# A gated attention and feed-forward block on 8 cores: the last group's feed-forward by tiles, merged first loads, another layout of the fold units, and a new order

**Profile.** The page is one execution under the profiler, slowest core; times in us unless marked ns, Lnnn a source line. Parts: engine busy times, 40 slices in busy tenths (PEclk is TensorE's granted clock), DMA queues, the critical chain, the costliest instruction groups (busy, mean ns, idle before and its releaser), DMA issues.

```text
span 145.1 us, 3137 instructions; the slowest of 8 cores (144.0 to 145.1 us)
## 1 busy us (share of the span) xinstructions
PE 138.2 (95%) x1069; PEld 123.3 (85%) x1069; DVE 106.4 (73%) x279; ACT 114.5 (79%) x400; POOL 68.3 (47%) x76
## 2 busy tenths in 40 slices
PE   6998999999999999999999999999999999999960
PEld 2377989989989999999999999999999999996630
DVE  1547799999898859678887587697979564656651
ACT  1256498999999999999999968968984893697820
POOL 1204144995802998849307995526333370143000
PEclk9999999999999999999999999999999999999997
DMA  3949900004000000000000000000000000000112
GB/s 84 249 138 315 273 10 5 5 0 145 0 0 0 5 0 2 0 5 0 0 5 0 2 2 2 5 0 0 0 5 0 0 0 5 2 0 0 36 37 76
DMA packets 3296, 5.11 MB, mean 35 GB/s; under 512 B 624, under 2 KB 1776, under 8 KB 3280
## 3 DMA queue, kind: packets, MB, share of 16 engines
q1 hardware_dynamic: 2768, 4.24, 10.0%
q10 hardware_dynamic: 512, 0.66, 1.5%
HBM read 4.38 MB, written 0.52 MB: 34 GB/s over the span
## 4 chain that ended last, share of the span: by engine, by line
PE 93%; DVE 2%; issue 1%; POOL 1%; ACT 0%; POOLq 0%; DVEq 0%
PE bank L376 20%; PE bank L317 15%; PE bank L319 14%; PE bank L318 14%; PE bank L421 10%; PE bank L459 5%; PE bank L557 5%; PE bank L324 2%; PE bank L529 2%; PE bank L339 1%; PE bank L515 1%; PE bank L502 1%; PE bank L410 1%; DVE a_lo L1060 1%; PE bank L477 1%
## 5 line engine op out<-in xcount | busy, mean ns | idle before, releaser
L789 ACT ACTIVATE probs<-bank,neg_max 128x128 f32<-128x128 f32 x128 | 46.2, 403 | 3.3 <-DVE neg_max L1085 3.3
L1428 POOL TENSOR_TENSOR probs<-probs,rsum 128x512 f32<-128x512 f32 x32 | 33.0, 1042 | 31.2 <-DVE rsum L1092 31.1
L376 PE MATMUL bank<-kvT,tT 128*128 128x128 f32 x256 | 33.7, 275 | 0.0
L376 PEld LDWEIGHTS bank<-kvT,tT 128*128 128x128 f32 x256 | 31.9, 191 | 2.1 <-ACT probs L789 0.7
L789 ACT ACTIVATION_READ_ACCUMULATOR probs<-bank,neg_max 128x1 f32 x128 | 31.0, 243 | 0.0
L1102 DVE TENSOR_TENSOR pt_lo<-bank,pt_hi 128x512 fp32r<-128x512 f32 x30 | 19.9, 683 | 4.0 <-ACT pt_hi L796 4.0
L1085 DVE TENSOR_REDUCE neg_max<-bank 128x4 f32<-128x512 f32 x32 | 21.9, 684 | 0.6
L770 ACT ACTIVATE tT<-bank 128x512 f32<-128x512 f32 x29 | 18.4, 634 | 3.9 <-PE bank L319 3.6
L796 ACT ACTIVATE pt_hi<-bank 128x512 fp32r<-128x512 f32 x30 | 17.7, 623 | 4.3 <-PE bank L421 3.0
L1080 DVE TENSOR_TENSOR bank<-bank,mask_add 128x256 f32<-128x256 f32 x32 | 13.7, 427 | 9.2 <-PE bank L376 8.9
L317 PE MATMUL bank<-latT_hi,a_hi 128*128 128x256 f32 x64 | 19.7, 308 | 0.4 <-DVE a_lo L1060 0.4
(11 more groups left out here) (104 smaller groups left out, 268.4 us busy)
## 6 DMA issues: line engine op xcount, KB each, us to landing
w_qk<-wkT SPq DMA_DIRECT2D x2, 256.0 KB, 4.4
w_qk<-wqT ACTq DMA_DIRECT2D x2, 256.0 KB, 5.6
w_vo<-wvT SPq DMA_DIRECT2D x1, 512.0 KB, 5.5
w_vo<-wo SPq DMA_DIRECT2D x1, 512.0 KB, 6.5
raw<-kv_in SPq DMA_DIRECT2D x1, 512.0 KB, 8.3
x<-x_in SPq DMA_DIRECT2D x1, 512.0 KB, 3.8
out<-raw SPq DMA_DIRECT2D x3, 128.0 KB, 1.8
raw<-kv_in SPq DMA_DIRECT2D x1, 256.0 KB, 3.9
```

The costliest lines, as they stand in the source:

```text
L376: mm = pe.matmul(sc_bank[h][:, n * P:(n + 1) * P], tT[:, g % 2, k, 2 * c:2 * c + 2, :].rearrange("p h q -> p (h q)"), kvT[:, g % 2, k, :], ...
L789: mm = act.activation(probs[:, e, c, :], sc_bank[h][:, n * P:(n + 1) * P], ACT.Exp, bias=neg_max[:, e, c:c + 1], accum_out=sums[:, e, c:c ...
L1428: pool.tensor_tensor(v, v, rsum[:, s % 2, HB * h:HB * (h + 1)].unsqueeze(2).to_broadcast([P, HB, KV]), ALU.mult).then_inc(probs_done, 1)
```

**Starting point.**

| | us |
|---|---|
| median of 3 runs | 147.13 (146.87 to 147.41) |
| profiled execution, its own time | 146.89 |
| its span, slowest core | 145.1 (cores 144.0 to 145.1) |
| PE busy | 138.2 (95%) |
| ACT busy | 114.5 (79%) |
| DVE busy | 106.4 (73%) |
| POOL busy | 68.3 (47%) |
| chain of waits that ended last | PE 93%, DVE 2%, issue 1%, POOL 1% |

**Reference program.**

```python
# per batch element: x 64x128, ctx 64x128; 16 heads of 64
lat = layernorm(x, gl, bl); kv = concat(layernorm(ctx, gm, bm), lat)      # 128 keys
q, k, v = lat @ Wq, kv @ Wk, kv @ Wv
x = x + tanh(g_xattn) * softmax(q k^T / 8, masked) v @ Wo
p = layernorm(x) @ U1                      # 128 -> 32
h = gelu(p @ V1 + b1)                      # 32 -> 512
x = x + tanh(g_ffn) * (h @ U2 @ V2 + b2)   # 512 -> 32 -> 128
```

**Patch.** Four things are done together.

1. The last feed-forward group (256 rows) is worked as two tiles of 128 rows, i = 3 and 4: `r_product`, `h_half`, `gelu_chunk` and `s_product` now take a tile index. Tile 3 writes all four chunks of h to bank 0, tile 4 to bank 7, and the transposes of tile 4 use bank 1. There are 8 gelu instructions of 128 columns in place of 4 of 256 for that group.
2. The first loads: `raw` for group 0 is one transfer (before, two halves on two queues); wq and wk come together as two transfers of 512 KB, one on the ACT queue and one on the SP queue (before, four of 256 KB). SP no longer waits for them before it issues its next loads; mask and rows moved to the ACT queue.
3. A fold unit covers four heads in a row, so that `t_first(0)` and `t_first(1)` wait for unit 0 alone, and not for units 0 and 1. `a_fold(0)` stands ahead of the first transposes, and the dummy matmuls go from 18 + 3 to 15 + 2.
4. All engines' lists are written in another order, with the same work in them.

```diff
-            return tile[:, :, :].rearrange("p (c e) d -> p e c d", e=2)[:, n % 2, 4 * m:4 * m + 4, :]
+            return tile[:, 4 * n:4 * (n + 1), :]
...
-        XT_BANKS = [t_bank, t_bank, t_bank, y_bank, y_bank]
+        XT_BANKS = [t_bank, t_bank, t_bank, y_bank, bank[1]]
-        H_BANKS = [(bank[n], bank[n + 1]) for n in (2, 2, 2, 0)]
+        H_BANKS = [(bank[2], bank[3])] * 3 + [(bank[0],) * 2, (y_bank,) * 2]
...
-            sp.dma_start(raw[0:DH, 0:GB, :], kv_in[0, 0:DH, :, :]).then_inc(raw_in[0], 16)
-            for n in range(2):
-                pairs = slice(NC // 2 * n, NC // 2 * (n + 1))
-                sp.dma_start(w_qk[:, 1, pairs, :], wkT[n]).then_inc(wqk_in[n], 16)
-            sp.wait_ge(wqk_in[0], 32)
-            sp.dma_start(mask_u8[:, :, :].rearrange("p b f -> p (b f)"),
-                         mask.partition_broadcast(P)).then_inc(mask_in, 16)
-            sp.dma_start(row[:, :, :], rows).then_inc(rows_in, 16)
+            sp.dma_start(raw[:, 0:GB, :], kv_in[0]).then_inc(raw_in[0], 16)
+            sp.dma_start(col[:, :], cols).then_inc(cols_in, 16)
+            sp.dma_start(w_qk[:, :, NC // 2:NC, :], wqkT[1]).then_inc(wqk_in[1], 16)
...
-                if p % 4 == 0:
-                    pe.wait_ge(a_lo_done, p // 2 + 2)
+                if p % 2 == 0:
+                    pe.wait_ge(a_lo_done, p // 2 + 1)
...
-            keep_warm(18)
+            keep_warm(WARMING)
+            a_fold(0)
             kv_transposes(0)
-            a_fold(0)
+            keep_warm(2)
             a_fold(1)
-            keep_warm(3)
             t_first(0)
...
-            h_half(1, 0)
             x_transposes(2)
             x_transposes(3)
+            h_half(1, 0)
+            h_half(1, 1)
             s_product(0)
-            h_half(1, 1)
             r_product(2)
+            r_product(3)
+            ffn_out(0)
             x_transposes(4)
-            ffn_out(0)
-            r_product(3)
+            s_product(1)
             h_half(2, 0)
+            r_product(4)
             h_half(2, 1)
-            s_product(1)
             h_half(3, 0)
             h_half(3, 1)
             ffn_out(1)
+            h_half(4, 0)
+            h_half(4, 1)
             s_product(2)
             s_product(3)
             ffn_out(2)
+            s_product(4)
...
-            act.dma_start(raw[DH:P, 0:GB, :], kv_in[0, DH:P, :, :]).then_inc(raw_in[0], 16)
-            act.dma_start(col[:, :], cols).then_inc(cols_in, 16)
-            for n in range(2):
-                pairs = slice(NC // 2 * n, NC // 2 * (n + 1))
-                act.dma_start(w_qk[:, 0, pairs, :], wqT[n]).then_inc(wqk_in[n], 16)
+            act.dma_start(w_qk[:, :, 0:NC // 2, :], wqkT[0]).then_inc(wqk_in[0], 16)
+            act.dma_start(mask_u8[:, :, :].rearrange("p b f -> p (b f)"),
+                          mask.partition_broadcast(P)).then_inc(mask_in, 16)
+            act.dma_start(row[:, :, :], rows).then_inc(rows_in, 16)
             load_exp_table()
+            a_hi_part(0)
             latents(0)
-            a_hi_part(0)
             a_hi_part(1)
...
-            gelu_chunk(1, 0)
             xT_hi_part(2)
             xT_hi_part(3)
+            gelu_chunk(1, 0)
             gelu_chunk(1, 1)
             gelu_chunk(1, 2)
+            gelu_chunk(1, 3)
             r_hi_part(2)
+            r_hi_part(3)
             xT_hi_part(4)
-            gelu_chunk(1, 3)
-            r_hi_part(3)
             gelu_chunk(2, 0)
+            r_hi_part(4)
```

More of the change, by code:

```diff
@@ L30 @@
 MASKED = 3.0e38
-WARMING = 18
-KEPT_WARM = 3
+WARMING = 15
+KEPT_WARM = 2
 THIRDS = 3
@@ L175, in in_pair, with cols_of, r_cols, h_cols @@
             return min(i, NG - 1) % 2, slice(first, first + len(tiles_of(i)))
+        def cols_of(i):
+            t = in_pair(i)[1]
+            return slice(t.start * P, t.stop * P)
+        def r_cols(i):
+            return slice(GT + cols_of(i).start, GT + cols_of(i).stop)
+        def h_cols(i, c):
+            n = c % 2 if i < NG - 1 else c
+            width = len(tiles_of(i)) * P
+            return slice(n * width, (n + 1) * width)
         def by_head(bank):
@@ L478, in x_transposes, with r_product @@
                 mm.then_inc(xT_done, 1)
-            def r_product(g):
-                if g == 0:
+            def r_product(i):
+                if i == 0:
                     pe.wait_ge(ffn_lo_done, 2)
                     pe.wait_ge(x1_done, 2)
[L485 to L489, removed]
+                e, part = in_pair(i)[0], cols_of(i)
+                pe.wait_ge(xT_lo_done, i + 1)
+                split3(XT_BANKS[i][0:R3, r_cols(i)], u1_hi[:, :], u1_lo[:, :], xT_hi[:, e, part],
+                       xT_lo[:, e, part]).then_inc(r_done, 1)
@@ L491, in h_half @@
+            def h_half(i, n):
                 if n == 0:
-                    pe.wait_ge(r_lo_done, g + 1)
-                if g == 0:
+                    pe.wait_ge(r_lo_done, i + 1)
+                if i == 0:
                     pe.wait_ge(pT_lo_done, 2 * NB - 1 + n)
-                elif g == 3:
-                    pe.wait_ge(x1_done, NG + n)
-                else:
[L499 to L503, removed]
+                elif i < NG - 1:
+                    pe.wait_ge(gelu_done, FC * (i - 1) + 2 * (n + 1))
+                else:
+                    pe.wait_ge(x1_done, i + 1)
+                for c in (2 * n, 2 * n + 1):
+                    mm = pe.matmul(H_BANKS[i][n][:, h_cols(i, c)], v1_stack[:, c * P:(c + 1) * P],
+                                   r_stack[:, in_pair(i)[0], cols_of(i)], start=True, stop=True)
@@ L504, in h_half, with s_product @@
                 mm.then_inc(h_done, 1)
-            def s_product(g):
-                pe.wait_ge(gelu_done, FC * (g + 1))
-                if g == 0:
+            def s_product(i):
+                pe.wait_ge(gelu_done, FC * (i + 1))
+                if i == 0:
                     pe.wait_ge(u_hi_done, 2 * NB - 1)
                 else:
-                    pe.wait_ge(s_out, g)
+                    pe.wait_ge(s_out, i)
                 for c in range(FC):
-                    mm = pe.matmul(s_bank[c * RANK:(c + 1) * RANK, 0:GT], u2_sb[:, c, :], gelu[:, g % 2, c, :],
-                                   start=True, stop=True)
+                    mm = pe.matmul(s_bank[c * RANK:(c + 1) * RANK, cols_of(i)], u2_sb[:, c, :],
+                                   gelu[:, in_pair(i)[0], c, cols_of(i)], start=True, stop=True)
@@ L578, in _ @@
             b_fold(1)
+            p_transposes(0, 0)
             t_beside(1, 0)
-            p_transposes(0, 0)
             scores(1, 1)
             t_beside(1, 1)
+            u_half(0, 0)
+            t_beside(1, 2)
+            scores(2, 0)
+            t_beside(1, 3)
             p_transposes(0, 1)
-            scores(2, 0)
-            t_beside(1, 2)
-            u_half(0, 0)
+            p_transposes(1, 0)
             scores(2, 1)
-            t_beside(1, 3)
+            t_beside(1, 4)
@@ L589, in _ @@
             u_half(0, 1)
-            scores(3, 0)
-            t_beside(1, 4)
-            p_transposes(1, 0)
             p_transposes(1, 1)
             t_beside(1, 5)
+            scores(3, 0)
+            t_beside(1, 6)
+            p_transposes(2, 0)
+            u_half(1, 0)
+            t_beside(1, 7)
             scores(3, 1)
-            u_half(1, 0)
-            t_beside(1, 6)
             kv_transposes(2)
-            p_transposes(2, 0)
-            t_beside(1, 7)
+            scores(4, 0)
@@ L601, in _ @@
+            u_half(1, 1)
             p_transposes(2, 1)
-            u_half(1, 1)
             t_beside(2, 0)
-            scores(4, 0)
+            p_transposes(3, 0)
             u_half(2, 0)
-            p_transposes(3, 0)
             t_beside(2, 1)
             scores(4, 1)
+            scores(5, 0)
             t_beside(2, 2)
+            p_transposes(3, 1)
+            p_transposes(4, 0)
+            t_beside(2, 3)
             u_half(2, 1)
-            scores(5, 0)
-            p_transposes(3, 1)
+            scores(5, 1)
@@ L627, in _ @@
             scores(7, 0)
+            t_beside(2, 6)
+            y_quarter(0, 0)
             t_beside(2, 7)
+            u_half(4, 1)
+            u_half(5, 0)
+            scores(7, 1)
             p_transposes(5, 1)
-            u_half(4, 1)
-            scores(7, 1)
+            p_transposes(6, 0)
             kv_transposes(3)
+            scores(8, 0)
             y_quarter(0, 1)
-            scores(8, 0)
-            p_transposes(6, 0)
             t_beside(3, 0)
-            u_half(5, 0)
+            u_half(5, 1)
@@ L651, in _ @@
+            y_quarter(0, 3)
             p_transposes(8, 0)
+            scores(10, 1)
+            t_beside(3, 4)
             u_half(7, 0)
[L653 to L656, removed]
+            p_transposes(8, 1)
             t_beside(3, 5)
[L658 to L661, removed]
             scores(11, 0)
             y_transposes(0)
+            u_half(7, 1)
@@ L664, in _ @@
```

(307 more changed lines are left out.)

222 lines of the change are left out of this document (92 added, 130 removed).

**After the run.** New time over old: 1.037, so slower.

| | before | changed |
|---|---|---|
| time, median of 5 runs, us | 147.13 (146.72 to 147.41) | 152.36 (151.41 to 153.24) |
| profiled execution, its own time | 146.89 | 153.24 |
| its span, slowest core | 145.1 | 150.1 |
| PE busy | 138.2 | 140.0 |

The change made the kernel slower: ratio 1.037, 95% interval 1.033 to 1.041. The forecast was 145.7 us, in a range of 144.4 to 147.4.

What follows compares the result with a forecast made beforehand. The prediction took TensorE to bound the kernel, at 93% of the chain of waits. From 147.1 us it took 1.0 for the head and 0.4 for the tail, giving 145.7 us, range 144.4 to 147.4.

Steps and rivals of the forecast that it cites:

- The joined transfer of raw shares bandwidth with the weights and may land some tenths later: Head: raw's joined transfer shares bandwidth with 512 KB of weights, may land some tenths later; statistics started at 4.14 us before.
- The first product moves from 11.99 to 10.8 us: Head: transposes ending at about 9.1 us, two 0.56 us copies, a 0.43 us subtraction, then the product; 1.2 us saved.
- The head saves 1.0 us: Head: 1.2 us saved by the earlier first product, counted as 1.0 us as raw may land later.
- The new order gives nothing in the middle, at best: Middle: TensorE busy all of the time, ScalarE 9.84 of 10 us; same work in new order, so no gain expected.
- The tail saves 0.4 us: Tail: gelu grows to about 3.8 us, but last product, copy and sum are one tile long; 0.4 us saved.
- The strongest way to the other side: short waits in the middle, 147.8 us: Middle: nearly full ScalarE and VectorE give TensorE 2 us of short waits, ending at about 147.8 us; slower given 0.13.

Runs made afterwards that it cites:

- the variant with the old loads: Changed kernel with all first loads as before, mask and rows behind SP's wait; new order, fold units and last-group tiles kept: 149.21 us, ratio 1.010.

**Why the prediction was wrong.**

**The main cause.** The mask was loaded beside the folded weights (wq and wk), and on some cores the second half of these came too late for it. The mask is a 1 KB row read for all 128 partitions; the change moved it (and `rows`) from the SP queue, behind a wait for the weights, to the ACT queue without one. From 6 to 8 us, with the mask under way, the 16 DMA engines of the slow cores show themselves busy for 0.82 to 1.00 of the time and move 34 to 42 GB/s; on the quick cores they move 246 to 273. The second half of wq and wk, 12.4 us from issue to landing on the slowest core and 8.2 on the quickest, is then late, TensorE waits up to 4.6 us, and on the slowest core its granted clock is then 0.50 until 19 us. With SP's wait put back and nothing else, the kernel stayed at 152.66 us; with the mask alone moved behind that wait as well it took 147.11, ratio to before 1.001. With mask and rows both behind it, it was 147.48. With the wait taken out of the kernel before, that one took 151.51 us, 1.028 of its time.

The Trainium skill, DMA: Bandwidth & Descriptors, section "Issuing engines are not separate DMA queues", says that DMAs started by different engines end up on the same 16 DMA engines and interleave. By that rule, a load on ACT's queue can hold up one on SP's, and the traces agree: the weights that came late were on SP's queue, the mask on ACT's. Why the mask's load is so slow was not tried; a mask laid out in memory once per partition, or an ordinary load of 128 KB in its place, would tell whether it is the repeated row.

Point by point:

- *The joined transfer of raw shares bandwidth with the weights and may land some tenths later.* It landed earlier: the statistics, which wait for it, started at 3.5 to 3.8 us by core, where they had at 4.0 to 4.4. The care was spent on the wrong transfer.
- *The first product moves from 11.99 to 10.8 us.* **This is the step that failed:** the chain was written as transposes, latents, latT_lo (the low part of the latents), product, without the second half of the folds, which stands in TensorE's list ahead of the product and needs a transfer. On the four slow cores of the changed kernel the product came at 14.04 to 16.08 us, behind waits of 3.2 to 4.6 us for that transfer. On the quick cores 1 and 4 it came at 10.99 and 11.00 us, so the number was met, but by luck: on core 1 latT_lo was ready at 10.06, and the product stood behind the second folds, which had waited 1.0 us for their weights. Only with the mask held back does the chain end as it was written: on core 1 latT_lo is ready at 11.03 and the product starts at 11.09. The prediction took the weights as landed, since in the kernel before TensorE never waited for them. It never waited because mask and four large loads stood behind a wait, which the diff removes in plain sight.
- *The head saves 1.0 us.* With the mask held back the first product starts 0.6 to 1.9 us earlier than before, by core. The size was right, under a condition that the change did not keep.
- *The new order gives nothing in the middle, at best.* This term was put at 0 and is 0.95 us of loss, even with the mask held back. From the start of the first product to the end of `y_last`, the last product of the attention, the kernel before takes 119.4 us on the five cores on which TensorE waits for no load there; with the mask held back it is 120.3 to 120.4 us on all eight cores. On core 3 the first product starts at 10.11 us (11.99 before), and `y_last` ends at 130.41 (131.37 before). The rows are the last rows of `y_last` before, and the first product and the last of `y_last` with the mask held back:

```profile
130.31 1.06 PE L459 MATMUL bank<-kvT,tT 128*128 128x128 f32 x8
```

```profile
10.11 0.39 PE L327 MATMUL bank<-latT_hi,a_hi 128*128 128x256 f32 x1
...
129.35 1.06 PE L469 MATMUL bank<-kvT,tT 128*128 128x128 f32 x8
```

  The loss is the same whether the first product starts at 10.11 or at 11.51 us, so an earlier start is passed on in full and the new lists take a fixed 0.95 us from it. TensorE's weight loads now wait for ScalarE's copies of tT, the output of the first products; before they had not. ScalarE is busy 10.00 of 10 us from 30 to 50 us, but it was as full before (9.98 and 9.96). In the kernel with the mask held back, one row of the waits of PEld on core 1 (us in total, times, longest), the same on all eight cores:

```profile
PEld bank L327 <- ACT tT L782: 1.4, 4, 0.8
```

  With the waits for other things behind the first product they are 2.1 us there and were 1.4 before, which is 0.7 of the 0.95; this is read from the traces and was not tried by a run.
- *The tail saves 0.4 us.* Right: from the end of `y_last` to the last sums 10.1 us in place of 10.5; on core 1 they end at 141.51, before at 141.86. The gelus took what was counted: 3.8 us for four of 256 columns and eight of 128, and on core 1 they run from 135.35 to 139.11. The row below has the last eleven of them, three of them wide.

```profile
135.88 3.23 ACT L857 ACTIVATE w_qk<-bank,col 128x256 f32<-128x256 f32 x11
...
140.90 0.61 DVE L1198 SCALAR_TENSOR_TENSOR raw<-bank,tanh_g,w_vo 128x128 f32<-128x128 f32 x2 [0.45 <-PE bank L534]
```

- *The strongest way to the other side: short waits in the middle, 147.8 us.* Such waits came, 1 us of them, but they were not what made the kernel slow.

So even without the mask's fault the change is worth nothing in time, and the forecast of 145.7 us would have missed. In the kernel with the mask held back, the slowest core's span is 0.6 us shorter than before (medians of the runs, 144.4 and 145.0), and with rows held back too 1.0 us (144.7 and 145.7). But the time outside of the span, device time less the longest span, is 2.7 us where it was 1.8, and takes it back. The prediction had no term for it.

**What to carry to other kernels.**

A wait in front of a group of loads can be a priority: before taking it away, list what will be in flight beside the transfer that the first matmul needs, on both queues, and ask of each how it is read, not only how large it is. In this kernel the load that repeats one short row for all partitions belongs behind everything that is waited for; whether laying it out in memory in full would do as well was not tried. Where spans of equal cores spread by microseconds, look at the DMA windows of a slow and a quick core first. And a new order of full lists is not free because the work is the same: compare the length of the middle itself, from its first product to its last, on several cores, since a gain in the head can hide a loss there.

**What the runs showed that was not expected.**

- With the mask (128 KB) under way, the slow cores moved 34 to 42 GB/s for 2 us with their 16 DMA engines busy, while 192 KB of rows beside the same weights cost nothing that the time shows (147.11 us with them, 147.48 without, each about equal to its own runs of before).
- The loss strikes some cores and not others, and not the same ones in each run: in five runs of the changed kernel the slowest core had 148.6 to 150.4 us and the quickest 143.3 to 143.9.
- The time outside of the span has two levels. It is 1.8 us in every run of the kernel before, also without its wait, and in the changed kernel with 20 more dummy matmuls. In the changed kernel and in its four variants with the loads alone changed it is 2.7 to 2.8 us in the median, and spreads from 2.0 to 3.1; one run of the variant with the old loads had 1.8. That is about 1 us of the loss of 5.2. No run here tells the cause; that 20 more instructions on TensorE take it away says that it is not the work of the tail.
